# A routed attention layer: rows sorted for eight batches at a time in place of four

### What does this kernel compute?

```python
h = _layernorm(x) * (1 + ca) + sa
scores = softmax(h @ gate_w.T)                 # 8 experts
rw, sel = top_k(scores, 2)                     # two experts per token
sorted_indices = argsort(batch * E + sel)      # rows by batch and expert
xe = x_sorted[...]                             # the last 256 rows of each segment
q, k, v = xe @ q_w.T, xe @ k_w[e].T, xe @ v_w[e].T
o = chunk_linear_attn(fm_q(q), fm_k(k), v)     # causal, state carried within a segment
out = rms_norm(sum over both experts of rw * o) @ o_w.T
x = x + ga * out
x = x + gb * ffn(_layernorm(x) * (1 + cb) + sb)   # 8 experts, 4 per token, all computed
```

### What does the change do?

Two groups of eight batches instead of four groups of four. The lines below the changed one are unchanged and give:

```diff
-SUPER = (4, 4, 4, 4)
+SUPER = (8, 8)
 BLOCKS = tuple(-(-(NT * TOPA * n + E - 1) // 4) * 4 for n in SUPER)
```

### Where does the old version spend its time?

The page is one execution under the profiler, slowest core; times in us unless marked ns, Lnnn a source line. Parts: engine busy times, 40 slices in busy tenths (PEclk is TensorE's granted clock), DMA queues, the critical chain, the costliest instruction groups (busy, mean ns, idle before and its releaser), DMA issues. The chain is left out here.

```text
span 1355.6 us, 27085 instructions
## 1 busy us (share of the span) xinstructions
PE 1087.1 (80%) x9330; PEld 778.2 (57%) x9330; DVE 880.3 (65%) x1823; ACT 683.7 (50%) x1653; POOL 589.3 (43%) x626
## 2 busy tenths in 40 slices
PE   2891159999888898988898856643999999999996
PEld 2571136666666666666666622322777777776774
DVE  5448856666677778777777673344666666666664
ACT  1461035555556666666666534321555555555553
POOL 2002724434765466543333454121545555545552
PEclk8895569999999999999999955556999999999999
DMA  9940223323333233322221110003324233243220
GB/s 318 369 181 31 90 81 111 99 85 93 116 104 92 86 99 99 96 76 62 74 60 58 33 35 21 11 0 96 97 80 130 70 98 112 70 116 95 70 78 15
DMA packets 83535, 125.71 MB, mean 93 GB/s; under 512 B 9040, under 2 KB 65872, under 8 KB 79312
## 3 DMA queue, kind: packets, MB, share of 16 engines
q1 hardware_dynamic: 73168, 98.86, 23.9%
q0 software_dynamic: 10240, 25.18, 5.5%
HBM read 71.32 MB, written 52.69 MB: 91 GB/s over the span
## 5 line engine op out<-in xcount | busy, mean ns | idle before, releaser
L1142 DVE SCALAR_TENSOR_TENSOR att<-reach,endrel,wide 128x1024 f32<-128x1024 f32 x160 | 204.4, 1278 | 137.6 <-PE wide L995 137.3
L1437 POOL TENSOR_TENSOR eg<-eg,hq 128x512 f32<-128x512 f32 x128 | 173.2, 1359 | 210.6 <-ACT eg L1532 182.6
L1561 DVE TENSOR_TENSOR epp<-ep,epp 128x512 fp32r<-128x512 f32 x160 | 149.2, 932 | 130.7 <-ACT epp L1537 129.2
L199 POOL DMA_INDIRECT routed_rows<-hq,idxs x128 | 135.3, 1057 | 155.5 <-DVEq L611 114.9
L756 POOL TENSOR_TENSOR sm<-su,headm 128x128 f32<-128x128 f32 x160 | 76.1, 476 | 233.1 <-DVE su L1154 231.3
L1481 PE MATMUL bank<-epp,w2p 128*128 128x512 f32 x480 | 156.1, 433 | 2.9 <-DVE epp L1561 2.9
L1537 ACT ACTIVATE epp<-ep 128x512 fp32r<-128x512 f32 x160 | 100.8, 630 | 104.4 <-DVE ep L1568 104.4
L978 PE MATMUL bank<-kvw,turned 128*128 x320 | 148.2, 545 | 4.6 <-ACT turned L843 3.5
L765 POOL DMA_INDIRECT gst<-attended_rows,idxs x128 | 133.4, 1042 | 33.5 <-issue 32.5
L850 ACT ACTIVATE k1s<-bank 128x128 f32<-128x128 f32 x160 | 44.4, 278 | 158.4 <-PE bank L978 158.4
L1481 PEld LDWEIGHTS bank<-epp,w2p 128*128 128x128 f32 x480 | 89.4, 189 | 40.1 <-issue 21.1
(11 more groups left out here) (269 smaller groups left out, 2128.0 us busy)
## 6 DMA issues: line engine op xcount, KB each, us to landing
hq<-weight_rows SPq DMA_DIRECT2D x16, 2048.0 KB, 9.6
routed_rows<-zero SPq DMA_DIRECT2D x4, 5120.0 KB, 24.2
rows<-routed_rows SPq DMA_DIRECT2D x80, 256.0 KB, 2.9
attended_rows<-ob SPq DMA_DIRECT2D x80, 128.0 KB
out<-fin SPq DMA_DIRECT2D x16, 256.0 KB, 2.4
routed_rows<-hq,idxs POOLq DMA_INDIRECT x128, 2.5
gst<-attended_rows,idxs POOLq DMA_INDIRECT x128
kw_raw<-in_k_w SPq DMA_DIRECT2D x1, 512.0 KB, 5.1
```

Of the source, the lines that this page charges most:

```text
L199: pool.indirect_dma_start(hs[s], bass.IndirectOffsetOnAxis(idxs[:, t, k:k + 1], 0), hq[:, t, :], None, bounds_check=BLOCKS[s] * P - 1, oob ...
L1142: dve.scalar_tensor_tensor(out=att[:, n % 2, :, :], in0=reach[:, :, :].rearrange("p a c -> p (a c)").unsqueeze(1) .to_broadcast([P, 4, 2 * ...
L1437: pool.tensor_tensor(g, g, rows_of(b % 2, n, n + 1), ALU.mult).then_inc(s_eu, 1)
L1561: dve.tensor_tensor(epp[:, (k - 1) % RING, 1, :], ep[:, (k - 1) % RING, :], epp[:, (k - 1) % RING, 0, :], ALU.subtract).then_inc(s_el, 1)
```

### How long did it take before?

| | before |
|---|---|
| median of 3 runs | 1360.83 us |
| the profiled execution's own time | 1357.36 us |
| its span | 1355.6 us |
| PE / DVE / ACT / POOL busy | 1087.1 / 880.3 / 683.7 / 589.3 us |
| mask of the scores (L1142), one per block | 160 x 1278 ns |
| scatter (L199) | 128 x 1057 ns |
| gather (L765) | 128 x 1042 ns |
| rows zeroed (the buffers' first contents) | 4 x 5120.0 KB |

### What did the forecast say?

Bounds in turn: GpSimd's scatters and VectorE's routing ahead of the loop, the attention loop, and a post-processing tail. Sum: 1361 + 53 + 16 = 1430 us; predicted 1429 us, range 1414 to 1440.

### What happened to the run time?

Slower: a run takes 5.5% more time than it did.

The changed kernel takes 1433.79 us (median of 9 runs, 1429.96 to 1438.93) against 1359.43 us before (10 runs, 1356.2 to 1363.77): a ratio of 1.0546, 95% interval 1.0525 to 1.0567, so about 74 us slower.

A forecast was written before the change was run, and what follows sets the result against it.

The forecast's parts named there:

- Ahead of the loop: Before the attention loop: a larger first routing and 64 scatters instead of 32 were to add 53 us.
- the three operations over slots x segments: In the routing before the loop: each grows from 1280 to 4608 elements, 1.49 us to some 5 us, +10.5 us.
- The other 7 us: In the routing before the loop: counting products and wider routing operations were estimated to add 7 us.
- The 64 scatters: On GpSimd before the loop: 1.40 us each, 89 us in all, ending near 231 us.
- The step that failed: At the barrier before the loop: scatters ending near 231 us replaced a barrier at 178 us, with no further wait counted.
- The loop: Attention plus post-processing tail: 105 - 183 + 95 = +16 us, as 48 slots of post-processing are no longer hidden.
- What follows the loop: The FFN after the loop and its tail: claimed to be untouched.
- The way it could have ended faster: Scatters hidden or far under 1.40 us each, and a full-clock tail: some 1345 us; chance of faster 0.02.
- about half its time: In the tail after the last block: the time the longer tail would take at full clock.

### Why was the prediction right?

The prediction was 1429 us, 1414 to 1440, and slower; measured are 1433.79 us. One step of it failed, a wait of 5.7 us at the barrier that it left out, and two of its terms came out close with some luck. The main cause: groups of eight batches put 57 us ahead of the attention loop and move 48 slots of post-processing from under the attention to a tail of their own, and the 16 blocks saved do not pay for either.

- **Ahead of the loop: forecast +53 us, measured +57.3 us.** Two parts came out as forecast. The first scatter was forecast 17.5 us later, for a larger first routing, and came 17.0 us later (124.55 to 141.53 us). Of this the three operations over slots x segments, priced at 10.5 us from a row, made 10.4 us. The other 7 us were an estimate for which no row was shown: the counting products and the wider operations added 7.9 us, and this routing happened to begin 1.3 us earlier. The 64 scatters were forecast at 89 us and to end near 231 us; they took 89.5 us and ended at 231.06 us. The 1.40 us each behind that figure is a mean of two things: scatters that start 1.28 us apart, and some that take longer, by 4.1 us in all before and 8.1 us after, nearly all of it beside operations of VectorE. That this extra doubled with the number of scatters is luck. That the scatters are a serial cost was shown by the kernel before with only the second group's 32 scatters moved ahead of the loop: 1405.03 us, 3.3% slower. The step that failed is the assumption that the barrier opens as soon as the last scatter is out: it priced the wait behind it at nothing. VectorE went on 5.66 us after it, and this had been hidden: before, VectorE arrived last, 8.4 us after the last scatter. With the moved scatters the same wait was 5.65 us. The way from the barrier to the first mask was 1.1 us shorter than before, which gives some of it back.
- **The loop: forecast +16 us, measured +14.7 us** (attention 80.9 us shorter, tail 95.6 us longer). The prices held: 3.24 us per slot of attention alone against 3.27 read before, 38.4 us for the last shared batch against the 38.2 read before, 19.8 us per tail batch against 19.8. Starting post-processing 32 slots later and nothing else made the kernel before 3.0% slower (1400.94 us), and saving the 16 blocks alone made it 2.2% faster (1329.43 us). That the saved blocks bring only 30 us, not 16 times 3.8 = 61 us, is what the forecast's sum says: each turns a shared slot into a tail slot.
- **The terms add.** With the moved scatters, the late start and 144 blocks together, but routing four batches at a time, the kernel took 1415.38 us, 4.0% over the kernel before, where the three runs sum to 4.1%; its attention and tail took 727.6 us, the changed kernel's 727.1 us. The 18 us to the changed kernel are the size of the 18.0 us by which the larger first routing delays its first scatter; that routing was not changed alone.
- **What follows the loop: forecast untouched.** It took 454.7 us against 451.4. In its last 50 us the granted clock was 0.85 in place of 0.97. Of the six other kernels tried, none of which changes this part, three show the same (0.82 to 0.84, and 454.9 to 456.8 us) and three don't (0.97, and 450.2 to 452.1 us). What decides it is open.
- **The way it could have ended faster** was a scatter run that is hidden or much quicker, and a longer tail at full clock. Neither came by itself. The scatters took 1.40 us each as before, and the tail's granted clock was 0.52. Raised to 0.92 by matmuls that nobody reads, the changed kernel took 1396.0 us and the kernel before 1342.12 us: the distance is still 54 us. So the clock makes up some 20 us of the 74, and the forecast had rightly priced it by rows at half clock; but "about half its time" for a warm tail was too much, the tail fell from 226.4 to 187.9 us, a sixth. Nor does the 1345 us named for this way follow from the forecast's own terms: without the 53 us, and with 114 tail slots at half of 1.98 us, they give 1264 us, and with only the 48 added slots at half 1330 us.

The Trainium skill, "TensorE: Matmul & The Clock Gate", section "What's actually happening", says that 1.2 GHz is the state TensorE falls back to and that activity releases it to 2.4 GHz. The traces agree: the granted clock was 0.99 over the attention, with TensorE at work for 448.7 of 500.7 us, 0.52 over the tail, with 150.9 of 226.4 us, and 0.92 over the tail with the added matmuls.

### What carries over to other kernels?

A stage that needs its whole group done before the next stage can start has a price in both directions: the first group's preparation stands ahead of everything, and the last group's follow-up behind everything. Before making groups larger to save padding, count the slots of each kind (first stage alone, both, second stage alone) before and after, and price each kind by a row; a piece of work saved in the shared stretch is worth only the difference between a shared and an unshared slot. When an engine that was second to arrive at a barrier becomes the last, look for time that passes behind its last visible instruction.

### What did the runs show of the hardware that was not expected?

**A wait behind the last indirect DMA.** At the end of the section with the scatters, VectorE goes on 5.66 us after GpSimd's last scatter instruction ends (231.06 to 236.72 us in the changed kernel, 215.92 to 221.57 us with the scatters moved, 211.28 to 216.93 us with the three edits together). The profile shows no instruction in that time. Nor does it show rows still on their way: the DMA engines' busy share is 0.36 in the first microsecond behind the last scatter, 0.01 at most in the next, and 0.00 in the three after that, in the first two of these kernels. What fills the rest of the wait was not tried.

**Scatters held by VectorE.** GpSimd's timeline of the changed kernel in the second routing, and VectorE's in the same stretch:

```profile
162.60 0.97 POOL L199 DMA_INDIRECT routed_rows<-hq,idxs  x1 [0.30 <-issue]
163.87 4.66 POOL L199 DMA_INDIRECT routed_rows<-hq,idxs  x1 [0.30 <-issue]
168.84 4.69 POOL L199 DMA_INDIRECT routed_rows<-hq,idxs  x1 [0.31 <-issue]
173.83 0.97 POOL L199 DMA_INDIRECT routed_rows<-hq,idxs  x1 [0.30 <-issue]
```

```profile
162.73 4.96 DVE L596 TENSOR_TENSOR within<-slot,segbeg 128x4608 f32<-128x4608 f32 x1
167.72 4.96 DVE L598 TENSOR_TENSOR within<-within,segend 128x4608 f32<-128x4608 f32 x1
172.71 4.95 DVE L600 TENSOR_REDUCE ends<-within 128x72 f32<-128x4608 f32 x1
```

Two scatters took 4.66 and 4.69 us in place of 0.97 us, ending 0.84 and 0.85 us after a VectorE operation with two SBUF inputs; beside the reduction, which has one input and is as long, they kept 0.97 us. It costs 7.4 us here. The kernel before shows the same on a smaller scale, GpSimd first and then VectorE:

```profile
155.39 2.07 POOL L199 DMA_INDIRECT routed_rows<-hq,idxs  x1 [0.30 <-issue]
157.76 1.22 POOL L199 DMA_INDIRECT routed_rows<-hq,idxs  x1 [0.30 <-issue]
159.29 0.97 POOL L199 DMA_INDIRECT routed_rows<-hq,idxs  x1 [0.31 <-issue]
```

```profile
155.12 1.49 DVE L596 TENSOR_TENSOR within<-slot,segbeg 128x1280 f32<-128x1280 f32 x1
156.65 1.49 DVE L598 TENSOR_TENSOR within<-within,segend 128x1280 f32<-128x1280 f32 x1
158.17 1.49 DVE L600 TENSOR_REDUCE ends<-within 128x40 f32<-128x1280 f32 x1
```

The first two end 0.85 and 0.84 us after the two operations with two inputs, and the third, beside the reduction, is not held. The Trainium skill, "SBUF — State Buffer", section "SBUF: two separate sides", says that VectorE operations with two SBUF inputs and GpSimd operations that read SBUF exclude each other for the whole instruction. The rows agree as far as the scatters go: they are held beside two inputs and not beside one. VectorE's own operations take 4.96 us with scatters beside them and without, so no wait of theirs shows. No run tested whether this rule is the cause.
